# Two regroupings in a gated attention and feed-forward kernel: weight sums and one gated product placed earlier, the last output tile made as two halves in two banks

### What does this kernel compute?

```python
def attention(q, k, v, mask):            # 512 wide, one head, no softmax
    qp, kp, vp = relu(q @ Wq + bq), relu(k @ Wk + bk), relu(v @ Wv + bv)
    logits = relu(qp @ kp.T) / sqrt(512) + mask
    return relu(logits @ vp)

def ffn(x):                              # weights are integers / 127, hidden width 1536
    return (silu(x @ wg.T) * (x @ wu.T)) @ wd.T

x = x + tanh(g_xattn) * attention(layernorm(x), ctx, ctx, mask)
x = x + tanh(g_ffn) * ffn(layernorm(x))
```

### Which lines change?

GpSimd makes the weight sums of blocks 0 and 1 as soon as the weights are checked and the last query tile of the second unit is made, ahead of the z0 sums; before, they came behind the z0 sums and a wait for the last normalised rows. VectorE makes the fourth gated product, `half_hidden(3)`, ahead of the two t3 sums instead of behind them. The last output tile is made as two halves of 256 columns: all 24 matmuls of the left half into `acc[3]`, then all 24 of the right half into `bank[3]`. Each half has its own signal, result and store; before, the two results and two stores of this tile both followed its last matmul.

```diff
+        def last_tile(h):
+            return (acc[TILES - 1], bank[TILES - 1])[h]
...
-            pool.wait_ge(split_done, ready_count(("z", 2, TILES - 1)))
-            for i in range(DC):
-                pool.tensor_tensor(z0[:, i, :], z_hi[:, i, :].bitcast(f32), z_lo[:, i, :].bitcast(f32), ALU.add).then_inc(z0_ready, 1)
...
             pool.wait_ge(down_checked, DOWN_LOADS)
-            pool.wait_ge(z_ready, 4 * TILES)
-            for c in range(HB):
+            pool.wait_ge(weight_checked, 2 * DC)
+            pool.wait_ge(group_ready, ready_count(("q", 1, DC - 1)))
+            weight_sums(0)
+            weight_sums(1)
+            pool.wait_ge(split_done, ready_count(("z", 2, TILES - 1)))
+            for i in range(DC):
+                pool.tensor_tensor(z0[:, i, :], z_hi[:, i, :].bitcast(f32), z_lo[:, i, :].bitcast(f32), ALU.add).then_inc(z0_ready, 1)
+            for c in range(2, HB):
                 weight_sums(c)
...
-            def result(b, j):
-                dve.wait_ge(acc_ready, acc_count(FFN_ROUND + b, j))
+            def result(b, j, halves=False):
                 t = b * TILES + j
-                for cols in result_parts(b, j):
-                    nc.vector.scalar_tensor_tensor(out=rows[:, t, cols], in0=(bank, acc)[b][j][:, cols], scalar=tg_ffn[:, 0:1],
+                for h, cols in enumerate(result_parts(b, j)):
+                    dve.wait_ge(acc_ready, acc_count(FFN_ROUND + b, j) + (h if halves else 0))
+                    tile = last_tile(h) if halves else (bank, acc)[b][j]
+                    nc.vector.scalar_tensor_tensor(out=rows[:, t, cols], in0=tile[:, cols], scalar=tg_ffn[:, 0:1],
                                                    in1=rows[:, t, cols], op0=ALU.mult, op1=ALU.add).then_inc(acc_free, 1)
...
+                half_hidden(3)
                 for i in range(2):
                     turned_sum(t3[:, i, :], t2[:, i, :], z0[:, i, :], i + 3)
-                half_hidden(3)
...
-                    result(1, j)
+                    result(1, j, halves=not large and j == TILES - 1)
...
+                def down_half(c, h):
+                    lhs, tile = slice((TILES - 1) * P, TILES * P), last_tile(h)
+                    cols = result_parts(UNITS - 1, TILES - 1)[h]
+                    mm(tile[:, cols], hid_hi(UNITS - 1, c)[:, lhs], down_again[c][:, cols], start=(c == 0), stop=False)
+                    last = mm(tile[:, cols], hid_lo(UNITS - 1, c)[:, lhs], down_again[c][:, cols], start=False, stop=(c == HC - 1))
+                    if c == HC - 1:
+                        last.then_inc(acc_ready, 1)
...
-                    for j in range(TILES):
+                    for j in range(TILES - 1):
                         for c in range(HC):
                             down_part(1, c, j)
+                    pe.wait_ge(acc_free, acc_count(FFN_ROUND, TILES - 1))
+                    for h in range(2):
+                        for c in range(HC):
+                            down_half(c, h)
```

### What did one profiled run look like?

How to read it: one execution, slowest core, us unless ns; L and a number is a source line. 1 busy time by engine, 2 the same in 40 slices (tenths; PEclk the granted TensorE clock), 3 DMA queues, 4 the chain that set the end, 5 groups by cost and what they waited for, 6 DMA issues and landing times.

```text
span 249.8 us, 2999 instructions; the slowest of 8 cores (246.6 to 249.8 us)
## 1 busy us (share of the span) xinstructions
PE 240.6 (96%) x1076; PEld 198.1 (79%) x1076; DVE 168.1 (67%) x265; ACT 115.5 (46%) x198; POOL 59.3 (24%) x77
## 2 busy tenths in 40 slices
PE   1999999999999999999999999999999999999994
PEld 0788888888888888888788688888888888888883
DVE  2655796747948899993582989788898799123111
ACT  3447354742324434263383687667577576000000
POOL 0207202005000000000809700757869200000000
PEclk9999999999999999999999999999999999999999
DMA  5999997998992000000000000000000990004121
GB/s 151 298 376 320 296 309 206 272 302 184 301 336 114 5 3 0 0 3 1 8 0 1 1 3 0 1 0 3 0 0 0 231 277 0 0 3 168 42 84 42
DMA packets 9944, 27.11 MB, mean 109 GB/s; under 512 B 816, under 2 KB 1072, under 8 KB 9920
## 3 DMA queue, kind: packets, MB, share of 16 engines
q0 software_dynamic: 4512, 13.18, 18.8%
q1 hardware_dynamic: 5408, 13.63, 17.2%
HBM read 24.71 MB, written 2.10 MB: 107 GB/s over the span
## 4 chain that ended last, share of the span: by engine, by line
PE 94%; DMA 2%; DVE 2%; issue 1%; DVEq 0%; SPq 0%
PE banks L1168 8%; PE banks L1169 8%; PE acc L1168 6%; PE acc L1169 6%; PE acc L1013 6%; PE acc L1011 6%; PE banks L1013 6%; PE acc L1012 6%; PE banks L1011 6%; PE banks L1012 6%; PE acc L1237 4%; PE acc L1236 4%; PE banks L1237 4%; PE banks L1236 4%; PE banks L1059 2%; PE banks L1106 2%
## 5 line engine op out<-in xcount | busy, mean ns | idle before, releaser
L415 POOL TENSOR_TENSOR staged<-turned 128x512 f32<-128x512 f32 x4 | 5.0, 1282 | 58.2 <-DVE turned L654 58.2
L1237 PE MATMUL banks<-gate_up,value_hidden 128*128 128x512 f32 x48 | 18.7, 389 | 0.0
L874 DVE SCALAR_TENSOR_TENSOR rows<-acc,small,rows 128x512 f32<-128x512 f32 (+1 forms) x5 | 3.1, 642 | 18.1 <-PE acc L1237 18.1
L683 DVE TENSOR_REDUCE small<-gate_up 128x1 f32<-128x1536 f32 x8 | 13.8, 1743 | 0.0
L464 ACT ACTIVATE key_query<-staged 128x512 fp32r<-128x512 f32 x8 | 4.9, 634 | 18.5 <-PE acc L1013 14.0
L1168 PE MATMUL acc<-turned,gate_up 128*128 128x512 f32 x32 | 12.7, 396 | 0.7 <-DVE whole_hidden L880 0.7
L1011 PE MATMUL acc<-shared,key_query 128*128 128x512 f32 x32 | 12.9, 404 | 0.0
L468 ACT ACTIVATE turned<-banks 128x512 fp32r<-128x512 f32 x12 | 6.5, 597 | 13.5 <-PE banks L1059 13.5
L1011 PE MATMUL acc<-value_hidden,key_query 128*128 128x512 f32 x32 | 12.6, 395 | 0.0
L1013 PE MATMUL acc<-shared,key_query 128*128 128x512 f32 x32 | 12.5, 391 | 0.0
L1169 PE MATMUL acc<-turned,gate_up 128*128 128x512 f32 x32 | 12.5, 390 | 0.0
(11 more groups left out here) (186 smaller groups left out, 707.3 us busy)
## 6 DMA issues: line engine op xcount, KB each, us to landing
mask_rows<-mask_t_dram SPq DMA_DIRECT2D x4, 1024.0 KB, 9.2
gate_up<-wu_t_dram POOLq DMA_DIRECT2D x4, 768.0 KB, 12.7
ffn_down<-wd_t_dram POOLq DMA_DIRECT2D x3, 1024.0 KB, 8.0
gate_up<-wg_t_dram POOLq DMA_DIRECT2D x4, 768.0 KB, 11.6
gate_up<-wd_t_dram POOLq DMA_DIRECT2D x4, 768.0 KB, 9.7
rows<-second_in_dram SPq DMA_DIRECT2D x4, 512.0 KB, 8.6
rows<-x_dram SPq DMA_DIRECT2D x8, 256.0 KB, 12.3
out_dram<-rows SPq DMA_DIRECT2D x7, 256.0 KB, 2.1
```

What stands on the lines that cost most here:

```text
L415: pool.tensor_tensor(z0[:, i, :], z_hi[:, i, :].bitcast(f32), z_lo[:, i, :].bitcast(f32), ALU.add).then_inc(z0_ready, 1)
L683: nc.vector.tensor_reduce(weight_max[:, DOWN_LOADS + i:DOWN_LOADS + i + 1], gate_up_piece(gate_up_order[i])[1].bitcast(f32), AX.X, ALU.max ...
L1237: last = mm(tile[:, :], hid_lo(b, c)[:, cols], down_again[c], start=False, stop=(c == HC - 1))
```

### How long did it take before?

| what | value |
|---|---|
| time, median of 3 runs | 251.07 us |
| time of the profiled execution | 251.58 us |
| span of its slowest core (core 3) | 249.8 us |
| spans of all cores | 246.6 to 249.8 us |
| TensorE (PE) busy | 240.6 us, 96% |
| weight loads (PEld) busy | 198.1 us, 79% |
| VectorE (DVE) busy | 168.1 us, 67% |
| GpSimd (POOL) busy | 59.3 us, 24% |
| TensorE's share of the chain that ended last | 94% |
| TensorE's granted clock | 1.0 on every core |

### Faster or slower?

About level: a run takes 0.33% less time than it did.

The changed kernel takes 250.36 us (median of 19 runs), the kernel before 251.1 us (median of 19 runs). The ratio is 0.9967, with a 95% interval of 0.9953 to 0.9981: 0.83 us less, between 0.5 and 1.2 us. (The two medians alone lie 0.74 us apart.)

A forecast was written before the change was run, and what follows sets the result against it. The prediction took TensorE to bound the kernel where the change acts, busy 96% of the span. From 251.07 us it took 0.7 us for the wait and 0.1 us for the last tile and end: 250.3 us, range 249.8 to 251.1 us.

The forecast's parts named there:

- TensorE bounds this stretch, and its one wait can be taken away: TensorE busy 96% of the span; the wait ahead of the matmul at 143.80 us, for the fourth gated product, goes.
- The wait was priced at its 0.71 us: TensorE's wait ahead of the matmul at 143.80 us, 0.71 us long, counted as minus 0.7 us.
- The moved weight sums were taken as harmless, and as what keeps the later low parts in time: GpSimd off the chain; t3 sums come 0.6 us later without weight sums beside them, low parts no later than now.
- z0 comes later without harm: About 11 us of weight sums delay z0's start from 119.7 to about 123 us; ready near 128, wanted at 136.7.
- The last tile costs 0.3 us more and the end 0.4 us less: Last tile: 48 matmuls of 256 columns, plus 0.3 us; one half result instead of two at the end, minus 0.4 us.
- The early store: The last tile's first store leaves some 3 us earlier and no longer shares the end.
- The rival, weight loads that need 188 ns each: Last tile's 256-column matmuls take 188 ns, not 120: 3.6 us more, 253.5 us; chance of slower by over 0.3%: 0.08.
- the first term: TensorE's wait for the fourth gated product is removed: minus 0.7 us.

### Why was the prediction right, and which of its terms was too small?

**The outcome.** 250.3 us was forecast and 250.36 us measured; the ratio of 0.9967 (0.9953 to 0.9981) is 0.83 us less, where 0.8 was forecast. The main cause is that TensorE no longer waits for the fourth gated product. From VectorE's third gated product to the result of the last output tile but one the kernel before took 102.56 us and the changed one 101.56 us, on the slowest core of each profile. With the moves but the last tile in one piece the kernel was 0.73 us faster than before (ratio 0.9971, 0.9958 to 0.9985); with the halves alone it could not be told from the kernel before (0.9989, 0.9974 to 1.0005).

**TensorE bounds this stretch, and its one wait can be taken away: right.** With nothing but the fourth product moved, the wait was gone and the kernel 0.9 us faster (ratio 0.9964, 0.995 to 0.9979). No new wait came up behind it: the same stretch was 101.56 us with this move alone, with the weight sums moved alone, with both, and with the whole change.

**The wait was priced at its 0.71 us: too small.** This is the term that was mis-sized. The stretch lost 1.00 us, since the idle time in a row is counted from the modelled end of the matmul before it, 0.39 us behind its start, while the next could start 0.23 us behind it (0.16 us), and since the first matmul behind the wait was followed by the next only after 0.34 us (0.11 us more), with some hundredths in the few that came then. A second pair of numbers fits: a core that waited for 1.02 us took 102.88 us for the stretch, 1.32 us more than without a wait. So a wait of TensorE cost its idle time and 0.3 us here. The Trainium skill says in "Perfetto Trace Analysis", in the table of TensorE's instruction, that the end which the profiler reports is computed from the instruction's size; the trace agrees, as the matmuls' durations of 0.39 us overlap at a distance of 0.23 us.

**The moved weight sums were taken as harmless, and as what keeps the later low parts in time: right, but they are worth as much as the moved product.** With the weight sums moved alone, VectorE in its old order, the wait was gone too, and the kernel 0.7 us faster (ratio 0.9972, 0.9949 to 0.9994). Beside GpSimd's sums the first t3 sum took 2.15 us and ended 0.5 us behind the last of them; without them it took 0.68 us, and both t3 sums together 1.28 us. The prediction gave the gain to the order on VectorE. In truth either move removes the whole wait, and the second of them adds nothing. The Trainium skill, "SBUF — State Buffer", section "Who interferes with whom", says that a `tensor_tensor` of VectorE with both inputs in SBUF contends with GpSimd's reads, and in "SBUF: two separate sides" that whichever comes second is blocked until the other is done. The traces agree with the first: sums with one operand in PSUM kept their 0.68 us beside a busy GpSimd. With the second they agree in that the sums of the two engines held one another up; whose turn comes between two of GpSimd's sums, which follow one another closely, differed from core to core. On six of the eight cores of the kernel before VectorE's sum was held up until GpSimd's last one was over; it ended at the same 142.5 us whether it began at 140.39 us or, in the run with only the fourth product moved, at 141.00 us. On the other two cores it took 0.77 and 0.75 us and GpSimd's next two sums 1.2 us each instead of 0.74. There TensorE did not wait for the fourth product, and the stretch took 101.73 and 101.75 us, only 0.2 us more than after the change. The prediction read its wait from one core and took it for all.

**z0 comes later without harm: right.** It was ready at 128.7 us and asked for at 136.8 us, forecast were 128 and 136.7. The weight sums of two blocks ahead of it took 12.4 us (111.3 to 123.7 us) and not about 11, as the first pair took 2.70 us instead of 1.44.

**The last tile costs 0.3 us more and the end 0.4 us less: right.** The tile took 5.75 us instead of 5.44, with 256-column matmuls at 120 ns. Behind its last matmul, from the start of the first result that follows it to the end of the span, 2.73 us were left instead of 3.21 on the slowest cores of the two profiles. Both together are 0.17 us less, where 0.1 was forecast. On the eight cores of each profile, what lies between the result of the last tile but one and the end fell from 8.57 to 8.65 us to 8.42 to 8.48 us on six, and stayed at 8.60 and 8.62 us on two. This lies inside the scatter of the times and is read from the traces alone. The early store brought little beyond the half result of 0.39 us.

**The rival, weight loads that need 188 ns each: it did not come about.** The rows of the loads kept their 0.19 us while they followed one another at 0.12 us, so that duration is no distance:

```profile
243.98 0.19 PEld L1241 LDWEIGHTS banks<-gate_up,key_query 128*128 128x128 f32 x1
244.10 0.19 PEld L1242 LDWEIGHTS banks<-gate_up,ffn_down 128*128 128x128 f32 x1
```

The turns of 128 columns with a load each, which the prediction read as 107 ns apart, are 109 ns apart (16 in 1.91 us, the last with its 0.27 us). There is a floor, but lower than 188 ns: with the last tile cut at column 384, the 128-column matmuls followed one another at 111 ns. The Trainium skill, "TensorE: Matmul & The Clock Gate", section "LDWEIGHTS (loading the stationary operand)", gives a load P / 1.2 ns for P columns; for 128 columns that is an estimate of 107 ns, and the 111 ns fit it. No run here has narrow matmuls without loads, so that the load sets the floor is not shown.

**Why the sum still came out.** The slowest cores of the two profiles put the whole change at 1.00 + 0.17 = 1.17 us, the timed runs at 0.83 us with an interval of 0.5 to 1.2 us. Two of the eight cores had next to no wait before, so that over all eight the stretch lost 0.85 us in the mean. And the time is that of the slowest core, while the spans of the eight lay 3.2 and 2.8 us apart in the two profiles; this scatter is wider than the 0.3 us that the first term was short. How much of the difference each accounts for is not shown. That the forecast matches to 0.1 us is in part luck.

### What carries over to other kernels?

Where a matmul waits for a short VectorE operation, look at what the operations ahead of it take against their usual duration before the order is changed: a sum with both operands in SBUF took 2.15 us instead of 0.68 beside GpSimd, and moving GpSimd's work or VectorE's order cured the same wait, once. Look at every core, too: two of eight did not have the wait, in the same execution. Price a wait of TensorE by the distance that it opens between two fixed points of the stream and not by its idle time alone: 0.71 us idle cost 1.00 us here. Cutting the last output tile pays only the one result that it takes off the end, less the fixed share of each further matmul, and not down to a width at which the matmuls no longer follow one another faster: two halves gained 0.2 us in the trace, while a cut that left a last part of 128 columns made the tile 1.1 us longer than one in the middle.

### What did the hardware show that was not expected?

- fp32r matmuls, each with a weight load of its own, followed one another at 227 ns for 512 columns, 174 for 384, 120 for 256 and 111 for 128, at the full granted clock: the columns at 2.4 GHz and about 13 ns, down to a floor of about 111 ns. Turns of 128 columns, each with a load, stood at 109 ns.
- A VectorE sum with two SBUF operands, begun while GpSimd's sums followed one another without a gap, was held up until the last of them was over on six of eight cores of the kernel before: 2.15 us when begun 1.61 us ahead of their end, and 1.52 us when begun about 1.0 us ahead of it in the run with only the fourth product moved. On the two other cores it took 0.77 and 0.75 us, and GpSimd's next two 1.2 us each instead of 0.74.
- TensorE's second matmul after a wait came 0.34 us after the first, where 0.23 is usual; so it did on core 1 of the kernel before, where the first came only 0.27 us behind the matmul ahead of it.
